# Attention tails: the denominator transfers issued by SyncE at the end of each group

## The edit

A new function, `tail_stage1`, holds the store of the denominators and the wide load. It is called where a group ends, right behind the eviction, and not two groups later. These two and the store of the reciprocals are issued by SyncE (`sp_dma`), on semaphores of their own; the broadcast load stays with GpSimd.

```diff
+        def tail_stage1(gt, attnU, uev):
+            g2_ = gt % 2
+            dwide = rowf[:, 32 * g2_ : 32 * g2_ + 8]
+            st_d = sp_dma(
+                f"sr{g2_}",
+                [(rtmp_d[g2_ : g2_ + 1, :], attnU[64:65, 0:1024])],
+                (uev, ldw_prev[g2_], nm_par2[g2_]),
+                f"std{p}.{gt}",
+            )
+            ld_w = sp_dma(
+                f"sw{g2_}",
+                [(dwide, rtmp_d[g2_ : g2_ + 1, :].rearrange("o (q c) -> (o q) c", q=128))],
+                (st_d, rcw_prev[g2_]),
+                f"ldw{p}.{gt}",
+            )
+            ldw_prev[g2_] = ld_w
+            return ld_w
+
         def flush_tail():
-            (gt, attnU, uev) = pending_tail.pop(0)
+            (gt, attnU, uev, ld_w) = pending_tail.pop(0)
...
-            st_d = gp_dma(
-                f"pr{g2_}",
-                [(rtmp_d[g2_ : g2_ + 1, :], attnU[64:65, 0:1024])],
-                (uev, ldw_prev[g2_], nm_par2[g2_]),
-                f"std{p}.{gt}",
-            )
-            ld_w = gp_dma(
-                f"pl{g2_}",
-                [(dwide, rtmp_d[g2_ : g2_ + 1, :].rearrange("o (q c) -> (o q) c", q=128))],
-                (st_d, rcw_prev[g2_], nm_par2[g2_]),
-                f"ldw{p}.{gt}",
-            )
-            ldw_prev[g2_] = ld_w
...
-            st_r = gp_dma(
-                f"pr{g2_}",
+            st_r = sp_dma(
+                f"sr{g2_}",
                 [(r_d[g2_ : g2_ + 1, :].rearrange("o (q c) -> (o q) c", q=128), rwide)],
                 (rc, nm_par2[g2_]),
                 f"str{p}.{gt}",
...
-            pending_tail.append((g, attnU, uev))
+            ld_w = tail_stage1(g, attnU, uev)
+            pending_tail.append((g, attnU, uev, ld_w))
```

## What the kernel has to compute

```python
scores = jnp.einsum('bqhd,bkhd->bhqk', q * scale, k) + bias      # causal bias
attn_weights = jax.nn.softmax(scores, axis=-1)
attn_output = jnp.einsum('bhqk,bkhd->bqhd', attn_weights, v)
out = attn_output @ c_proj_kernel.T + c_proj_bias
x = _layernorm(x + out)
x = _layernorm(x + ffn(x))
```

## Baseline

| what | value |
| --- | --- |
| times measured before | 3524.46 and 3723.0 us |
| time of the profiled execution | 3528.28 us |
| span of its slowest core | 3526.7 us |
| span of the eight cores | 3497.4 to 3526.7 us |
| TensorE, ScalarE, VectorE, GpSimd busy | 2721.6, 1650.4, 754.0, 404.9 us |
| attention stage | from about 170 to 2190 us of the span |
| VectorE's wait for the wide load (L706) | 105.4 us in 8 waits, the longest 13.8 us |

### Profiler output for the unedited kernel

One profiled execution on the slowest core, in us unless ns is written; L12 is line 12 of the kernel. 1 busy time (PEld: TensorE's weight loads), 2 busy tenths in 40 slices (PEclk: granted clock), 3 DMA queues, 4 the chain that ended last, 5 costly groups with the idle time before them and its releaser, 6 DMA issues.

```text
span 3526.7 us, 41758 instructions; the slowest of 8 cores (3497.4 to 3526.7 us)
## 1 busy us (share of the span) xinstructions
PE 2721.6 (77%) x14421; PEld 1221.5 (35%) x14609; DVE 754.0 (21%) x2136; ACT 1650.4 (47%) x1969; POOL 404.9 (11%) x575
## 2 busy tenths in 40 slices
PE   5688687787687687588687674377589999999997
PEld 3432123222123222123222111133355666666564
DVE  3342142232232242232241111133000000000000
ACT  0046645647555547545557684144234343333433
POOL 1011111111111111111111211011200000000000
PEclk9899998999898999898899997688899999999998
DMA  5300000010100000100100001966631011111110
GB/s 76 45 7 10 23 18 10 7 31 7 28 13 10 22 16 7 31 10 10 28 10 10 25 10 40 198 204 224 144 71 56 31 46 45 37 55 37 55 31 25
DMA packets 75787, 155.15 MB, mean 44 GB/s; under 512 B 13856, under 2 KB 38592, under 8 KB 73536
## 3 DMA queue, kind: packets, MB, share of 16 engines
q0 software_dynamic: 38880, 101.49, 12.0%
q1 hardware_dynamic: 36704, 50.98, 5.0%
HBM read 135.14 MB, written 50.86 MB: 53 GB/s over the span
## 4 chain that ended last, share of the span: by engine, by line
PE 60%; DMA 12%; issue 10%; ACT 10%; DVE 7%; POOL 1%; DVEq 0%; ACTq 0%; POOLq 0%; SPq 0%
PE ps L1300 12%; PE ps L1249 12%; PE ps L832 11%; ACT arena L787 7%; PE ps L757 6%; PE ps L389 3%; PE ps L379 3%; DMA arena<-x 3%; PE ps L968 3%; DMA arena<-w 2%; PE ps L572 2%; PE ps L562 2%; DMA arena<-wqkv 2%; DMA rb<-r_s 2%; DVE arena L427 2%
## 5 line engine op out<-in xcount | busy, mean ns | idle before, releaser
L787 ACT ACTIVATE arena<-ps,cbt 128x1024 bf16<-128x1024 f32 x896 | 976.9, 1112 | 477.7 <-PE ps L757 476.3
L832 PE MATMUL ps<-arena 128*65 128x512 bf16 x2304 | 730.4, 400 | 288.6 <-DVE arena L813 156.1
L1249 PE MATMUL ps<-arena 128*128 128x256 bf16 x4096 | 537.9, 275 | 44.5 <-ACT arena L1270 26.8
L1300 PE MATMUL ps<-arena 128*128 128x512 bf16 x1932 | 514.4, 382 | 51.8 <-DVE stats L1362 22.5
L1270 ACT ACTIVATE arena<-ps,b1f 128x256 bf16<-128x256 f32 x512 | 237.3, 473 | 604.8 <-PE ps L1300 569.6
L1249 PEld LDWEIGHTS ps<-arena 128*128 128x128 bf16 x4096 | 402.0, 99 | 210.8 <-issue 62.0
L757 PE MATMUL ps<-arena 64*128 64x512 bf16 x2304 | 463.9, 400 | 0.0
L832 PEld LDWEIGHTS ps<-arena 128*65 128x65 bf16 x2304 | 182.5, 112 | 562.7 <-issue 533.0
L803 ACT ACTIVATE arena<-ps,cbt 128x1024 bf16<-128x1024 f32 (+3 forms) x256 | 199.5, 793 | 317.9 <-PE ps L757 317.8
L757 PEld LDWEIGHTS ps<-arena 64*128 64x128 bf16 x2304 | 110.3, 93 | 501.4 <-issue 501.3
L1300 PEld LDWEIGHTS ps<-arena 128*128 128x128 bf16 x2048 | 199.1, 98 | 189.5 <-issue 57.9
(11 more groups left out here) (99 smaller groups left out, 1758.0 us busy)
## 6 DMA issues: line engine op xcount, KB each, us to landing
rb<-r_s POOLq DMA_DIRECT2D x64, 256.0 KB, 3.5
arena<-x SPq DMA_DIRECT2D x8, 2048.0 KB, 11.5
x_s<-arena POOLq DMA_DIRECT2D x8, 2048.0 KB, 7.8
arena<-x_s SPq DMA_DIRECT2D x16, 1024.0 KB, 6.3
out<-arena POOLq DMA_DIRECT2D x16, 1024.0 KB, 8.3
arena<-x POOLq DMA_DIRECT2D x16, 512.0 KB, 7.8
attn_s<-arena POOLq DMA_DIRECT2D x8, 1024.0 KB, 6.0
arena<-attn_s SPq DMA_DIRECT2D x64, 128.0 KB, 11.4
```

The costliest lines, as they stand in the source:

```text
L787: return sc.activation(Pb, quad, AF.Exp, bias=cbcol, scale=0.125)
L832: r = t.matmul(PS[0:65, 3072 + 512 * hh : 3584 + 512 * hh], va[:, 65 * (NKT * hh + j) : 65 * (NKT * hh + j) + 65], Pb[:, 512 * hh : 512 * ...
L1249: r = t.matmul(bank(bki)[:, 0:TGC], w1sb[:, FF * fc + 128 * hc : FF * fc + 128 * hc + 128], x2Tt[:, TGC * fc : TGC * fc + TGC], start=(fc ...
L1300: r = t.matmul(bank(2 + 2 * tc + oh), htile[:, 128 * tc : 128 * tc + 128], w2sb[:, 1024 * hc + 512 * oh : 1024 * hc + 512 * oh + 512], sta ...
```

## Expected

The prediction took the serial chain of waits through GpSimd at each pair end as the limit there. Eight ends give 34 us, less 7 inside pairs: 27 us less from 3526.7; forecast 3497 us, range 3460 to 3530.

## Measured

The edit saved 1.3% of the run time.

The kernel with the change takes 0.9867 of the time before, with a 95% interval of 0.9852 to 0.9882: 1.3% faster, about 47 us of 3524. The profiled execution took 3477.98 us, and its slowest core has a span of 3476.5 us (3526.7 before). The mean span of the eight cores fell from 3512.3 to 3462.8 us.

What follows compares the result with a forecast made beforehand.

Steps and rivals of the forecast that it cites:

- the change acts at the pair ends: At the end of each of eight head pairs, groups 6 and 7 are normalised one after the other; eight ends give 34 us.
- The size of one pair end: At each pair end: 6.7 us less at GpSimd, against 2.4 us on SyncE; net about 4.3 us.
- the queueing on SyncE: Store of group 6's reciprocal stands behind group 7's store and the issue of its wide load: an estimated 2.4 us.
- the 0.5 us kept for the issue of that broadcast: At GpSimd the stretch from 421.83 to 429.05, 7.2 us, shrinks to the broadcast's issue, about 0.5 us: 6.7 us less.
- VectorE's earlier release: At the pair ends it brings nothing further, since the weight load still ends last.
- the seven pieces of 38.2 us: TensorE's weight transposes of the next pair (L351) wait for a load behind the tails, 38.2 us in seven pieces.
- The 7 us lost in the pairs: Inside a pair the 2.4 us delay reaches loads that L540 waits for (four waits, 49.5 us); costs 7 us.
- The way to the other side: If SyncE transfers of these small rows take 5 us where GpSimd's took 1.7, the kernel takes about 3557 us.

## Review

### Why the prediction was right, and where its size was off

Each group of queries ends in a tail: its softmax denominators are stored to DRAM, loaded back over 128 partitions, inverted on VectorE, stored again, loaded as a broadcast, and multiplied in on GpSimd. Groups 6 and 7 are the last two of a pair of heads, and an eviction is VectorE's copy of a finished group's rows.

Main cause, as measured: at each pair's end the tails of groups 6 and 7 stood one behind the other on GpSimd, and the change lets group 7's denominators be stored and loaded while group 6 is normalised. From the last eviction to the last multiplication the time fell from 22.6 to 16.2 us (last pair, mean of eight cores). Put back into series by one wait, with the three transfers (both stores and the wide load) on SyncE in the old place in the program and only group 7's store held until group 6 is multiplied, the kernel took 0.9964 of the time before; without that wait it took 0.9819.

- The forecast, 3497 us and 0.8% less, lay on the right side and its range held the time; the gain was 47 us and not 27. (27 us less than the span of 3526.7 us that the sum names would be 3500 us; 3497 is 27 less than the measured 3524.)
- That the change acts at the pair ends and nowhere else to any profit: right. With only groups 6 and 7 of each pair changed, the kernel took 0.9854, as good as the whole change (0.9867).
- The size of one pair end, forecast as 4.3 us at all eight (6.7 saved on GpSimd less 2.4 for the reciprocal's store that queues behind group 7's transfers on SyncE): this is the term that was mis-sized. The first six pair ends lost 6.0 us each, the seventh 8.1, the last 7.1. Three parts of it were wrong. First, the queueing on SyncE costs 1.4 us and not 2.4: with the three transfers on SyncE in the old place, where nothing queues ahead of that store, the tail took 14.8 us, against 16.2 with the change. The estimate took GpSimd's 1.66 us for a transfer that took 1.21 us on SyncE, with a shorter issue. Second, the whole stretch of 7.2 us between group 6's multiplication and the second broadcast went, and not 6.7: the 0.5 us kept for the issue of that broadcast did not appear. In the chain of the kernel after, the broadcast starts where the multiplication ends (420.80 us). These two terms as measured give 5.8 of the 6.0 us. Third, the seventh end is another case, which the next point tells.
- That VectorE's earlier release brings nothing further, since the weight load ends last: right at the first six pair ends, not at the seventh. At the six TensorE waits for the key and query weights of a following pair in every case (of the seven pieces of 38.2 us that the prediction read, six stand there and one, of 1.1 us, at the kernel's start), and the transposes of these weights start 6.3 us sooner after the last eviction (31.6 to 25.3 us), as much as the tail is shorter (6.2 us). With the new order but all transfers issued by GpSimd, TensorE's longest wait behind the masks fell from 14.7 to 6.3 us at a pair end, and yet the six ends shrank by 2.2 us only, as the tail did. At the seventh end no further pair's weights are loaded; there that kernel gained 5.3 us and the change 8.1.
- The 7 us lost in the pairs, where value weights are loaded behind a delayed tail: too much. The stretch from the fifth to the sixth eviction of these three pairs grew by 0.2 to 0.5 us each, about 1 us in all. With the three transfers on SyncE in the old place, so without the queueing, that stretch became 0.6 to 1.2 us shorter than before. All stretches outside the pair ends together cost about 5 us.
- The way to the other side, SyncE transfers of 5 us in place of 1.7: did not come. The two stores took 1.2 and 1.4 us, the wide load about 1.5.
- The Trainium skill, DMA: Bandwidth & Descriptors, "Issuing engines are not separate DMA queues", says that starting transfers on several engines saves only the time to start them. The transfers themselves became little shorter here (1.66 to 1.21 us and 1.67 to 1.41 us). For this kernel the sentence covers the smaller part: what was saved is a stretch of 7.2 us that stood behind another group's multiplication, and the single wait that puts it back takes four fifths of the gain (0.9819 to 0.9964) with the same three transfers still on SyncE.

What stays open: why the other stretches of the pairs took some 5 us more with the change. 3.6 of them stand between the fourth and the fifth eviction, where the kernel with only groups 6 and 7 changed shows under 1 us more; it was not taken apart.

### What to carry to other kernels

Look for chains of small dependent transfers that share an in-order issuer with work that waits, and count them where two such chains meet with nothing to cover them, here only at the pair ends: 16 of 64 tails held the whole gain. Give the second chain an issuer that has nothing else in line, and put on it first what the first chain still needs: calling the new chain earlier in the program cost about 0.5% here (0.9867, against 0.9819 with the transfers in their old place). Read what a freed engine will run into next, end by end: where a weight load still ended last, VectorE's release was worth nothing, and where none followed, the same change gained 8.1 us in place of 6.0.

### What the runs showed of the hardware

- A store of 4 KB to DRAM took 1.66 us issued by GpSimd and 1.21 us issued by SyncE; the store of the wide reciprocals, 4 KB too, took 1.67 and 1.41 us. The Trainium skill, DMA: Bandwidth & Descriptors, "Specifications", gives about 1 us to the first byte for GpSimd's path and about 0.6 us for SyncE's; the 0.45 us between the two forms of the first store are near that difference, the 0.26 us of the second are less.
- A broadcast load that GpSimd issues after a wait shows 0.48 us of issue in the chain ahead of it (413.68 to 414.16); the one that it issues straight after its own multiplication shows none (420.80).
- With all transfers issued by GpSimd in the new order, group 7's reciprocal was stored only behind group 6's multiplication (420.11, behind 418.90 and 1.20 us): the waits of one issuer were served in the order of the program.
- VectorE's mask multiplications took at most 227 ns in the kernel before. In the kernel after, where VectorE no longer stands still while GpSimd multiplies, 53 of the 4096 on the eight cores took over 300 ns, up to 1337, every one of them while GpSimd multiplied for a tail; the median stayed at 220 ns. GpSimd's longest multiplication went from 1472 to 1589 ns. That they slow each other was not tried by itself.
